# Order of the last weighings and of the ones matmuls between them, in a gated cross-attention block

### What is the reference?

```python
q = _fq_sym(transpose(q * scale), axis=-1); k = _fq_sym(k, axis=-1); v = _fq_sym(v, axis=2)
attn = jnp.einsum('bhqd,bhkd->bhqk', q, k)
attn = jax.nn.softmax(attn.astype(jnp.float32), axis=-1)
attn = _fq_unsigned(attn, axis=-1)
out = jnp.einsum('bhqk,bhkd->bhqd', attn, v)
...
x = x + jnp.tanh(g_xattn[0]) * _L0_xattn_ref(_layernorm(x, axis=-1), ctx_2048, ...)
x = x + jnp.tanh(g_ffn[0]) * _L0_ffn_ref(_layernorm(x, axis=-1), ...)
```

### Which lines change?

The weighings of the last two heads are ordered anew, those of head 14 begin directly behind head 13's last one, and the last two turnings of head 15 stand between them. The ones matmuls of the stretch are cut from 14 + 5 x 5 to 2 and one block of 16 ahead of head 15's weighings.

```diff
--- before.py
+++ after.py
@@ -43,8 +43,8 @@
 WG = 4
 ORDER = [WG - 1] + list(range(WG - 1))
 FILL = [4, 4, 4, 2] + [0] * (H - 4)
-ORDER14 = [0, 1, 3, 2]
-ORDER15 = [1, 3, 0, 2]
+ORDER14 = [0, 1, 2, 3]
+ORDER15 = [1, 0, 3, 2]
 E = 64
 I = 64
 EG = 4
@@ -934,15 +934,17 @@
             spare = pw[:, 2, 0:P]
             stay_awake(6, spare)
             weigh(H - 3, 2)
-            stay_awake(14, spare)
+            stay_awake(2, spare)
             weigh(H - 3, 3)
-            for g in (2, 3):
-                turn_packed(H - 1, g)
-            for u in (H - 2, H - 1):
-                for n in range(WG):
-                    weigh(u, n)
-                    if u == H - 2 or n == 0:
-                        stay_awake(5, spare)
+            weigh(H - 2, 0)
+            turn_packed(H - 1, 2)
+            weigh(H - 2, 1)
+            turn_packed(H - 1, 3)
+            weigh(H - 2, 2)
+            weigh(H - 2, 3)
+            stay_awake(16, spare)
+            for n in range(WG):
+                weigh(H - 1, n)
 
             stay_awake(8)
             pe.wait_ge(o_ready, 1)
```

### What did one profiled run look like?

The page is one execution under the profiler, slowest core; times in us unless marked ns, Lnnn a source line. Parts: engine busy times, 40 slices in busy tenths (PEclk is TensorE's granted clock), DMA queues, the critical chain, the costliest instruction groups (busy, mean ns, idle before and its releaser), DMA issues.

```text
span 302.4 us, 6386 instructions; the slowest of 8 cores (300.2 to 302.4 us)
## 1 busy us (share of the span) xinstructions
PE 266.4 (88%) x2566; PEld 204.6 (68%) x2566; DVE 258.1 (85%) x425; ACT 210.5 (70%) x202; POOL 212.5 (70%) x163
## 2 busy tenths in 40 slices
PE   0496899999999998988788888888888998899996
PEld 0495788888888886654555555555555797688885
DVE  1869997999999889999999999999999986676641
ACT  3414334444544458899999999999999895866631
POOL 9629677677767668889988888888888965222220
PEclk9998899999999999999999999999999999999999
DMA  5999336333255423786688894454400029993000
GB/s 123 275 358 293 29 104 175 110 105 101 67 168 133 125 63 80 134 135 117 170 186 191 184 198 85 81 85 85 81 2 0 2 65 285 318 355 157 1 1 17
DMA packets 22404, 39.66 MB, mean 131 GB/s; under 512 B 4195, under 2 KB 16886, under 8 KB 21750
## 3 DMA queue, kind: packets, MB, share of 16 engines
q1 hardware_dynamic: 14342, 32.03, 43.8%
q10 hardware_dynamic: 8032, 7.23, 7.7%
HBM read 29.11 MB, written 8.32 MB: 124 GB/s over the span
## 4 chain that ended last, share of the span: by engine, by line
PE 44%; DVE 43%; ACT 6%; POOL 3%; DMA 2%; issue 2%; SPq 1%; DVEq 0%; POOLq 0%; ACTq 0%
DVE s L1141 31%; PE pt L770 5%; PE pacc L1003 5%; ACT e L623 4%; PE pk L85 3%; PE pk L86 3%; PE pk L87 3%; PE pv L85 3%; PE pv L86 3%; PE pv L87 3%; PE pgu L85 2%; PE pgu L87 2%; PE pgu L86 2%; POOL pT L508 2%; DMA vT<-in_ctx 2%
## 5 line engine op out<-in xcount | busy, mean ns | idle before, releaser
L1141 DVE TENSOR_SCALAR_CACHE_REDUCE s<-ps 128x1024 f32<-128x1024 f32 (+2 forms) x112 | 116.9, 1106 | 1.2 <-PE ps L840 1.1
L508 POOL TENSOR_SCALAR pT<-words 128x2048 bf16<-128x2048 uint8 (+1 forms) x56 | 87.3, 1577 | 7.9 <-ACT words L630 6.3
L623 ACT ACTIVATE e<-s,bias,sq 128x6404 uint8<-128x6404 f32 x15 | 86.0, 5730 | 1.1
L840 PE MATMUL ps<-kT,qT 128*128 128x512 bf16 (+2 forms) x208 | 61.9, 374 | 11.3 <-DVE s L1141 7.2
L551 ACT ACTIVATE vT<-pv,bv 128x512 f32<-128x512 f32 (+1 forms) x25 | 15.7, 677 | 43.4 <-PE pv L87 43.4
L449 POOL TENSOR_TENSOR kr<-kq 128x1024 f32<-128x1024 f32 (+1 forms) x13 | 24.3, 1873 | 26.0 <-DVE kq L1092 26.0
L85 PE MATMUL pk<-wkv_hi,ctx_hi 128*128 128x256 f32 x94 | 31.2, 331 | 3.4 <-DVE kint L1085 3.4
L840 PEld LDWEIGHTS ps<-kT,qT 128*128 128x128 bf16 x208 | 13.6, 97 | 28.9 <-DVE s L1141 25.8
L885 PEld LDWEIGHTS po<-v,pT 128*128 128x128 bf16 (+1 forms) x832 | 26.7, 96 | 9.2 <-POOL pT L508 6.1
L535 POOL TENSOR_TENSOR act_in<-gu,share 128x256 f32<-128x256 f32 (+1 forms) x17 | 10.1, 595 | 29.4 <-DVE gu L1225 29.3
L885 PE MATMUL po<-v,pT 128*128 128x16 bf16 (+1 forms) x832 | 28.3, 170 | 1.4 <-POOL pT L508 0.7
(11 more groups left out here) (201 smaller groups left out, 634.5 us busy)
## 6 DMA issues: line engine op xcount, KB each, us to landing
w<-in_experts SPq DMA_DIRECT2D x16, 768.0 KB, 10.5
kT<-kT_parts SPq DMA_DIRECT2D x13, 600.4 KB, 6.5
vT<-in_ctx SPq DMA_DIRECT2D x11, 512.0 KB, 11.1
kT_parts<-turned ACTq DMA_DIRECT2D x11, 384.0 KB, 5.0
kT_parts<-turned ACTq DMA_DIRECT2D x11, 240.0 KB, 3.9
kT<-turned SPq DMA_DIRECT2D x36, 48.0 KB, 3.8
wkv<-in_Wkv SPq DMA_DIRECT2D x2, 256.0 KB, 5.2
vT<-in_ctx SPq DMA_DIRECT2D x2, 256.0 KB, 5.1
```

The lines of the kernel that those rows point to most:

```text
L508: nc.gpsimd.tensor_scalar(*unpacking(u % 2, g), 1.0, 0.0, ALU.mult, ALU.add).then_inc(unpacked, 1)
L623: nc.scalar.activation(e8[:, u % 2, :], s[:, u % 2, :], ACT.Exp, bias=bias[:, u % 2:u % 2 + 1], scale=sq[:, u:u + 1], accum_out=sums[:, u: ...
L840: mm = nc.tensor.matmul(ps[:, piece_buffer(u, c), b - a:b - a + m], qT[:, u, :], kT[:, u % NEAR, b:b + m], start=True, stop=True)
L1141: nc.vector.tensor_scalar(s[:, j, a:a + w], ps[:, piece_buffer(u, c), 0:w], 1.0, None, ALU.mult, ALU.max, accum_out=smax[:, j, c:c + 1]).t ...
```

### How long did it take before?

| | before |
|---|---|
| device time, median of 3 runs | 305.12 us (303.86 to 306.02) |
| the profiled execution's own time | 304.21 us |
| its span on the slowest core | 302.4 us |
| TensorE matmul busy | 266.4 us (88%) |
| VectorE busy | 258.1 us (85%) |
| ScalarE busy | 210.5 us (70%) |
| GpSimd busy | 212.5 us (70%) |

### What happened to the run time?

The edit saved 0.62% of the run time.

The changed kernel takes 302.66 us (median of 11 runs) where the kernel before, timed beside it, takes 304.52 us (median of 11). The ratio is 0.9938 with a 95% interval of 0.9917 to 0.9959: between 304.52 x 0.0041 = 1.2 us and 304.52 x 0.0083 = 2.5 us less, 1.9 us in the middle.

A forecast was written before the change was run, and what follows sets the result against it. The prediction took TensorE alone to set the pace in the tail of attention, with the gain passing on to the TensorE-bound experts: 305.1 - 1.2 = 303.9 us, range 302.4 to 305.3 us, within 1% at 0.93.

The forecast's parts named there:

- The term for the ones matmuls: Tail of attention, last weighings: 21 of 39 ones matmuls go, at 0.058 us each, worth 1.2 us.
- The order, given no value of its own: Last weighings and transposes: they stay the same in number and only their order moves; no time was assigned to this.
- What ends the stretch next: End of attention: VectorE's group of head 15 is there at 248.15 us, the last weighing takes 0.39 us, end at 248.6 us.
- The gain passes on, through VectorE's splitting of the expert weights, to the experts: Behind attention: VectorE's two weight splits, 2.35 us, follow at once with inputs ready, so TensorE-bound experts get the gain.
- The rival, a clock that falls for want of ones matmuls: Last weighings: clock falls to 1.2 GHz, four weighings and the block take twice as long, +2.5 us, giving 306.4 us.

### Why was the prediction right, and what it left out?

The main cause of the gain is that TensorE runs 21 ones matmuls fewer in the last weighings, a stretch in which it had no gap and its end started all that follows. From VectorE's last bias, a small step ahead of the last head's exponentials, to the attention output the kernel took 11.88 us before and 10.74 us after. With the count cut and the order left as it was, the stretch was 11.17 us; with the new order and the full count, 11.91 us; with 21 ones matmuls added back to the changed kernel at an early place where TensorE waits for VectorE anyway, 10.73 us.

- **The term for the ones matmuls** (21 x 0.058 = 1.2 us): right. The stretch got 1.14 us shorter.
- **The order, given no value of its own** ("only their order moves"): right for the order alone, which moved the stretch by less than 0.05 us. It is incomplete for the two together: without the new order only 0.71 of the 1.14 us came through, since TensorE then reached the last two turnings of head 15 before ScalarE's exponentials and waited. The order is what lets the freed time be used.
- **What ends the stretch next:** the prediction had VectorE's last unpacking ready 0.15 us ahead of the last weighing. It had more room. That unpacking started 7.51 us after the bias in place of 7.69 us, and ended 250.04 - 0.39 - (246.91 + 2.28) = 0.46 us ahead of the last weighing. With the block of 16 ones matmuls taken out, it was ScalarE's first group of head 15, not VectorE's, that TensorE waited for, and the stretch fell only to 10.59 us.
- **The gain passes on, through VectorE's splitting of the expert weights, to the experts:** right. From the output to the layer norm's first step, the sum it works on, it is 2.61 us in both kernels, and the expert stage keeps its length within 0.02 us.
- **The rival, a clock that falls for want of ones matmuls:** it did not come; the granted clock was 1.00 on all cores of the changed kernel from 244 to 253 us. Without the block of 16 it fell to 0.50 on six of eight cores, and the time was 304.10 us in place of 302.66 us. The Trainium skill's page "TensorE: Matmul & The Clock Gate", section "What's actually happening", says that the slow clock is the default and activity releases it; the 0.50 granted behind TensorE's 0.56 us of idle time agrees. Two cores kept 1.00 with the same idle time, so the idle time alone did not settle it.
- **What the sum left out:** a wait of TensorE ahead of turning the layer norm's result (h2) for the router, 0.60 us in the chain of the slowest core before, 0.31 us on the mean of the cores and 0.19 us in a second profile of the unchanged kernel. It is gone in the changed kernel, and in all four other kernels that were measured. It goes with a 16 KB packet of an instruction queue that comes 3.0 us or more after the attention output; that the packet causes it is not shown, and why it comes so late in one kernel and not in another is open.
- **The size:** the forecast was 305.1 - 1.2 = 303.9 us, the median 302.66 us, 0.26 us inside the lower end of the range. Of the 1.2 us between them, 0.6 us is the base: the kernel before has a median of 304.52 us over 11 runs, where the three known runs gave 305.12 us. The wait at h2 is another 0.2 to 0.3 us on the mean of the cores. The trace thus shows 1.14 + 0.31 = 1.45 us of the measured 1.2 to 2.5 us. The wait may be worth more in the time of the slowest core, as it differs from core to core: the new order with all 39 ones matmuls, which has neither the shorter stretch nor the wait, was 0.2 to 1.1 us faster than the kernel before. What may lie beyond that is not traced to anything.

### What carries over to other kernels?

Matmuls that only hold the clock are work like any other where TensorE sets the end: count them in the chain of waits, and keep few, where the engine would otherwise wait. Cutting them paid in full here only because the next useful instruction was ready, so put the work in the order in which its inputs come. And take away the last block only with the granted clock in view: the block of 16 cost 0.15 us of the stretch, and without it the kernel was 1.4 us slower. Blocks between 0 and 16, and the same 16 spread among the weighings, were not tried.

### What was not expected of the hardware?

The wait ahead of h2 is labelled in the timeline as a wait for VectorE, which had been done for 0.90 us on the core with the longest one. Eight cores with the same program lost 0.0 to 0.67 us to it in one execution and 0.0 to 0.86 us in another. And with the block of 16 ones matmuls out, the same 0.56 us of idle time stood ahead of a fall to 0.50 of the granted clock on six cores, and left two at 1.00.
